# Sinkhorn column peaks: from the exponential's bias into matmuls of 256 columns

### What is the reference?

```python
for _ in range(5):
    la = la - logsumexp(la, axis=-1, keepdims=True)
    la = la - logsumexp(la, axis=-2, keepdims=True)
la = la - 0.5 * (logsumexp(la, axis=-1, keepdims=True) + logsumexp(la, axis=-2, keepdims=True))
attn = exp(la)
out = jnp.einsum('bhij,bhjd->bhid', attn, v)      # 128 sequences of 128 tokens, 4 heads of 16
```

### What was edited?

The peaks `cmax` are added into the second half too, by two matmuls per unit, each 256 columns wide: the identity is the weight and the peaks, broadcast along the row, are what moves. The exponential of the second half then needs no bias of its own, so one instruction takes the four sequences of a unit. The order lists of ScalarE, VectorE and TensorE are changed beside it.

```diff
@@ ScalarE, exp
-                        for ji, (t, peaks) in enumerate(((k_ij, rmax), (k_ji, cmax))):
-                            for i in range(2):
-                                for m in range(2):
-                                    ins = e.activation(t[parity][:, h, 4 * half + 2 * i + m, :],
-                                                       pair_rows(n, m, ji)[:, i * S:(i + 1) * S], ACT.Exp,
-                                                       bias=peaks[:, n % 2, m, i:i + 1],
-                                                       accum_out=row_sums[:, h, 4 * half + 2 * i + m:4 * half + 2 * i + m + 1] if ji == 0 else None)
+                        for i in range(2):
+                            for m in range(2):
+                                b = 4 * half + 2 * i + m
+                                e.activation(k_ij[parity][:, h, b, :], pair_rows(n, m, 0)[:, i * S:(i + 1) * S], ACT.Exp,
+                                             bias=rmax[:, n % 2, m, i:i + 1], accum_out=row_sums[:, h, b:b + 1])
+                        ins = e.activation(k_ji[parity][:, h, 4 * half:4 * half + 4, :].rearrange(
+                            "p (i m) t -> p m i t", m=2), both_rows(n, 1), ACT.Exp)
                         ins.then_inc(s.exped, 1)
@@ ScalarE, step
-                    square("x", k - 2)
                     exp(k + 1, 1 - par, 2)
                     rows_out(k, 5)
+                    square("x", k - 2)
                     exp(k + 1, 1 - par, 3)
+                    square("a", k + 2)
                     rows_out(k, 6)
-                    square("a", k + 2)
...
                     exp(k + 1, 1 - par, 5)
+                    square("e", k - 2)
                     rows_out(k, 8)
-                    square("e", k - 2)
...
                     copy_z(k + 2)
+                    exp(k + 1, 1 - par, 7)
                     high(k - 2)
-                    exp(k + 1, 1 - par, 7)
                     rows_out(k, 10)
@@ VectorE, step (further lists change in the same manner)
                     largest(k + 1, 0, s.scored, 0, rmax, s.rmaxed)
+                    average_attended(k - 2)
+                    largest(k + 1, 1, s.scored, 0, rmax, s.rmaxed)
                     largest(k + 1, 0, s.rowed, 1, cmax, s.cmaxed)
-                    average_attended(k - 2)
                     factor(k, 2)
                     variance("f", k + 2)
-                    largest(k + 1, 1, s.scored, 0, rmax, s.rmaxed)
                     largest(k + 1, 1, s.rowed, 1, cmax, s.cmaxed)
...
@@ TensorE, shift
                         e.wait_ge(ready, G(k) * UNITS + n + 1)
+                        if along:
+                            for m in range(2):
+                                e.matmul(pair_rows(n, m, 1), one_ident[:], bcast(peaks[:, n % 2, m], S),
+                                         start=False, stop=True, skip_group_check=True)
                         for m in range(2):
                             for i in range(2):
@@ TensorE, step
                     score(k + 1, 0)
                     turn(k, 1)
+                    score(k + 1, 1)
                     product(k, par, 2)
                     shift(k + 1, 0, rmax, s.rmaxed, 0, s.rowed)
                     weigh(k - 1, 1 - par)
                     turn(k, 2)
+                    shift(k + 1, 1, rmax, s.rmaxed, 0, s.rowed)
                     shift(k + 1, 0, cmax, s.cmaxed, 1, s.coled)
-                    score(k + 1, 1)
                     product(k, par, 3)
-                    shift(k + 1, 1, rmax, s.rmaxed, 0, s.rowed)
                     back(k - 1)
...
                     turn(k, 6)
+                    score(k + 1, 5)
                     shift(k + 1, 4, cmax, s.cmaxed, 1, s.coled)
-                    score(k + 1, 5)
```

More of the change, by code:

```diff
@@ L1605, in step @@
                     pick_first(k - 3)
+                    attended(k - 1)
                     largest(k + 1, 2, s.scored, 0, rmax, s.rmaxed)
-                    attended(k - 1)
                     largest(k + 1, 2, s.rowed, 1, cmax, s.cmaxed)
                     factor(k, 4)
+                    affine(k + 2)
                     largest(k + 1, 3, s.scored, 0, rmax, s.rmaxed)
-                    affine(k + 2)
-                    variance("x", k - 2)
                     largest(k + 1, 3, s.rowed, 1, cmax, s.cmaxed)
@@ L1615, in step @@
                     average_prepared(k + 2)
+                    result(k - 1)
                     largest(k + 1, 4, s.scored, 0, rmax, s.rmaxed)
-                    result(k - 1)
+                    variance("x", k - 2)
                     largest(k + 1, 4, s.rowed, 1, cmax, s.cmaxed)
@@ L1624, in step @@
                     factor(k, 7)
+                    largest(k + 1, 6, s.scored, 0, rmax, s.rmaxed)
                     average_experts(k - 2)
-                    largest(k + 1, 6, s.scored, 0, rmax, s.rmaxed)
                     largest(k + 1, 6, s.rowed, 1, cmax, s.cmaxed)
@@ L1630, in step @@
                     largest(k + 1, 7, s.scored, 0, rmax, s.rmaxed)
-                    gates(k - 3)
                     largest(k + 1, 7, s.rowed, 1, cmax, s.cmaxed)
                     factor(k, 9)
+                    gates(k - 3)
                     router(k - 2)
```

### What does the profiler show before the change?

One profiled execution on the slowest core, in us unless ns is written; L12 is line 12 of the kernel. 1 busy time (PEld: TensorE's weight loads), 2 busy tenths in 40 slices (PEclk: granted clock), 3 DMA queues, 4 the chain that ended last, 5 costly groups with the idle time before them and its releaser, 6 DMA issues. The chain is left out here.

```text
span 3732.2 us, 139557 instructions
## 1 busy us (share of the span) xinstructions
PE 3470.1 (93%) x50593; PEld 2230.0 (60%) x50593; DVE 2540.5 (68%) x4872; ACT 2795.3 (75%) x6343; POOL 2174.2 (58%) x3042
## 2 busy tenths in 40 slices
PE   5999999999999999999999998499999996799999
PEld 3566656665666566656666665278888885344443
DVE  5888878888888788878888886346666764322222
ACT  2788888888888888888888887466666663466665
POOL 3777767776777677767777775135555554233333
PEclk8999999999999999999999999699999998799999
DMA  3333333333333333333333331000000000233332
GB/s 101 100 90 90 94 87 90 91 92 93 91 91 92 88 91 90 93 87 91 90 92 92 91 90 53 1 3 3 3 3 3 3 3 2 63 72 69 79 73 56
DMA packets 247585, 250.57 MB, mean 67 GB/s; under 512 B 42320, under 2 KB 242384, under 8 KB 242896
## 3 DMA queue, kind: packets, MB, share of 16 engines
q1 hardware_dynamic: 247120, 244.29, 23.6%
HBM read 138.81 MB, written 105.38 MB: 65 GB/s over the span
## 5 line engine op out<-in xcount | busy, mean ns | idle before, releaser
L404 DVE TENSOR_REDUCE mx<-scores 128x8 bf16<-128x1024 f32 x768 | 935.3, 1218 | 184.9 <-PE scores L838 184.5
L414 DVE TENSOR_TENSOR biased<-scores,bias 128x512 f32<-128x512 f32 x768 | 525.3, 684 | 183.0 <-PE scores L850 182.9
L594 POOL TENSOR_TENSOR rstd<-var,minus_half 128x4 f32<-128x4 f32 x384 | 395.8, 1031 | 321.5 <-DVE var L476 320.2
L677 ACT ACTIVATE prob<-scores 128x512 f32<-128x512 f32 x768 | 457.9, 596 | 142.7 <-PE scores L856 140.1
L680 ACT ACTIVATE prob<-biased 128x512 f32<-128x512 f32 x768 | 482.0, 628 | 100.9 <-DVE biased L414 95.6
L873 PE MATMUL attended<-prob,v 128*32 128x128 f32 x12288 | 486.2, 279 | 26.6 <-issue 14.6
L850 PE MATMUL scores<-neg_ident,mx 128*128 128x128 bf16 x6144 | 476.9, 221 | 15.8 <-DVE mx L404 14.1
L2003 ACT ACTIVATE m_hid<-m_bank,m_b 128x512 f32<-128x512 f32 x512 | 324.0, 683 | 204.2 <-PE m_bank L1964 204.2
L856 PE MATMUL scores<-bias,ident 128*128 128x512 f16 x1536 | 459.6, 381 | 0.0
L850 PEld LDWEIGHTS scores<-neg_ident,mx 128*128 128x128 bf16 x6144 | 360.3, 98 | 117.5 <-DVE mx L404 47.5
L873 PEld LDWEIGHTS attended<-prob,v 128*32 128x32 f32 x12288 | 292.8, 109 | 189.0 <-issue 109.9
(11 more groups left out here) (267 smaller groups left out, 6920.5 us busy)
## 6 DMA issues: line engine op xcount, KB each, us to landing
q_image<-qt SPq DMA_DIRECT2D x768, 128.0 KB
left<-q_image SPq DMA_DIRECT2D x384, 128.0 KB, 2.1
right<-q_image SPq DMA_DIRECT2D x384, 128.0 KB, 2.2
m_gate_rows<-gates_dram SPq DMA_DIRECT2D x64, 512.0 KB, 6.2
out<-x_sb SPq DMA_DIRECT2D x8, 512.0 KB, 3.8
moe_w_sb<-moe_w SPq DMA_DIRECT2D x1, 1024.0 KB, 6.6
hid<-mlp SPq DMA_DIRECT2D x1, 768.0 KB, 4.7
bias<-c_bias SPq DMA_DIRECT2D x2, 256.0 KB, 3.0
```

Of the source, the lines that this page charges most:

```text
L404: e.tensor_reduce(mx[:, 2 * (pair % 2):2 * (pair % 2) + 2, :], pairs_ps[:, pair % 2].rearrange("p h (b t) -> p h b t", t=S), AX.X, ALU.max ...
L414: e.tensor_tensor(biased[:, pair % 2, :].rearrange("p (b t) -> p b t", t=S), score_ps[2 * pair % SBANKS][:].rearrange("p (b t) -> p b t", ...
L594: e.tensor_tensor(rstd[:], var[:], c.minus_half[:, 0:GB], ALU.pow).then_inc(rooted, 1)
L677: e.activation(prob[:, 2 * pair + 1, :], score_ps[(2 * pair + 1) % SBANKS][:], ACT.Exp, scale=SCALE).then_inc(s.exped, 1)
```

### How long did it take before?

| | |
|---|---|
| time, median of 3 | 3734.91 us |
| the profiled execution's own time | 3734.07 us |
| its span | 3732.2 us |
| PE (TensorE) busy | 3470.1 us, 93% |
| ACT (ScalarE) busy | 2795.3 us, 75% |
| DVE (VectorE) busy | 2540.5 us, 68% |
| POOL (GpSimd) busy | 2174.2 us, 58% |
| mean granted clock of TensorE | 0.974 of full speed |

### What was predicted before the run?

TensorE, busy 96.61 us of 100, was taken as the bound. Per round 2.0 us added less 1.0 us that comes back leaves 1.0 us, 16 us in 16 rounds: 3750 us forecast, range 3732 to 3768.

### Did it help?

New time over old: 1.0028, so close to no change.

The kernel after the change takes 3745.0 us (median of 12 runs, 3742.46 to 3747.41), beside 3734.76 us before (12 runs, 3731.36 to 3737.84): a ratio of 1.0028, 95% interval 1.0019 to 1.0037, so it is slower by about 10 us. The profiled execution took 3744.56 us, with a span of 3742.7 us and a mean granted clock of 0.974, as before.

A forecast was written before the change was run, and what follows sets the result against it.

The forecast's parts named there:

- 2.0 us of added work: Sinkhorn stage, each round: two matmuls of 256 columns per unit on TensorE, eight units at an estimated 0.25 us.
- 1.0 us that comes back: Each round: a filled 0.46 us gap, about 0.25 us of wait used, about 0.3 us saved at the last turn.
- TensorE is what ends last: Middle of the Sinkhorn stage: TensorE busy 96.61 us of 100, ScalarE 68.88, VectorE 70.94.
- The price of the added matmuls: TensorE, each unit: 512 more columns, as many as one shift of 0.33 us; estimated 0.25 us, 2.0 us per round.
- the 0.46 us gap ahead of the second product: TensorE waits there for VectorE; the second unit's scores, now standing ahead of that product, were to fill the 0.46 us.
- the last unit's addition falls into a wait: Ahead of the tenth product: the last unit's added matmuls fall into TensorE's wait, giving back about 0.25 us.
- the 0.62 us gap ahead of the last turn: TensorE waits there for ScalarE's copy; the shorter exponential and later cast were to save about 0.3 us of it.
- 1.0 us per round in 16 rounds: Sinkhorn stage: the net loss of 1.0 us in each of 16 rounds makes 16 us.
- The way to the other side: TensorE's idle nearly closed, matmuls only 0.1 us per unit: round 0.7 us shorter, 3724 us; chance of faster 0.15.
- the forecast's list of the gaps: TensorE's gaps inside a round: 0.62 us before the last turn and 0.46 us before the second product.

### Why was the prediction right?

The main cause of the slower time is that the change put two matmuls of 256 columns per unit on TensorE, the engine that ends last in this stage. Without them, all else kept, the kernel took 3719.24 us instead of 3745.0: they cost 25.8 us, and what the change gives elsewhere is about 15 us (the kernel before, run beside it, took 3733.99).

Below, the new form is the added matmuls with the single exponential, and the new order is the changed lists of the engines. A steady round is one of rounds 5 to 15, and a stretch such as product 10 to turn 10 is counted on TensorE from start to start. In a steady round the forecast had 2.0 us of added work and 1.0 us that comes back; the runs show 1.89 us and 0.71 us.

- **That TensorE is what ends last, and that work moved to it from ScalarE costs time.** Right. TensorE was busy 96.6 us in 100 before, ScalarE 68.9. ScalarE's share fell to 57.6 and the kernel got slower. The new form with all lists in the old order took 3748.7 us, slower than before by a ratio of 1.0041 (1.0026 to 1.0057).
- **The price of the added matmuls, estimated as 0.25 us per unit, 2.0 us per round.** Right: they hold TensorE 0.23 us, and a steady round without them is 1.89 us shorter. The Trainium skill, "TensorE: Matmul & The Clock Gate", section "Wait — 56ns, not 53.3ns?", gives the start-to-start time of back-to-back matmuls at the full clock as the columns over 2.4 GHz and about 2.5 ns; an estimate from it is 218 ns for two of 256 columns. The trace agrees (0.23 and 0.24 us, granted clock 1.00 there).
- **That the second unit's scores would fill the 0.46 us gap ahead of the second product.** Right in size with the new form: the gap went, and in the new order the stretches from turn 1 to product 2 and from turn 2 to turn 3 together take 5.08 us, where the old order with the same form takes 5.57, 0.49 us more. Other shifts moved in these stretches too, so the scores alone are not shown to give it.
- **That the last unit's addition falls into a wait, 0.25 us.** Right for the wait itself, which the last line of the timeline below shows as 0.48 us: turn 9 to product 10 takes 1.08 us before and 1.07 us with the added matmuls, in the old order and the new. But in the new order the addition is paid for one stretch later: without the added matmuls product 10 to turn 10 takes 2.60 us, with them 2.81 us. The trace shows how: the last unit's exponentials start 1.16 us after the ninth turn instead of 0.94, and the last row copy, which stands behind them, 3.54 us after it instead of 3.32.
- **That the shorter exponential and the later cast save about 0.3 us of the 0.62 us gap ahead of the last turn.** This step was wrong. The cast was moved behind the exponential but is still ahead of the row copy, so the gap grew to 0.86 us and product 10 to turn 10 from 2.58 to 2.81 us. With the copy put ahead of the cast the gap closed to 0.40 us and a round took 0.46 us less. What the shorter exponential does give came elsewhere, too: 0.31 us ahead of the ninth turn, where the kernel before had a wait that the forecast had not seen.
- **That 1.0 us per round in 16 rounds makes 16 us.** The stage took 13.9 us more, and it is partly luck that this is so near: the loss of a round was put too low (1.18 us), the number of rounds that lose it too high. Rounds 5 to 15 together lost 12.9 us and what follows them 1.7 us, but the first four gained 0.7 us. The first two of these, with no products yet in the first, took 86.9 us instead of 88.7; a wait of TensorE there for an exponential fell from 3.3 to 2.3 us. The next two lost 1.1 us. The whole kernel took only 10.2 us more, with the forecast at 15. In the profiled executions 3.4 us of the stage's loss are missing from the whole; they lie ahead of the stage and behind it, in code that did not change, and why is not shown.
- **The way to the other side, that the shorter ScalarE work and the order close nearly all idle time and the matmuls cost only 0.1 us per unit.** It fell on both halves: the matmuls cost 0.236 us per unit, and without them a steady round takes 44.88 us, 0.71 us less than before and not 1.5.

The new order is no gain by itself. Put on the old form it took 3759.98 us, a ratio of 1.0077 (1.0061 to 1.0092), and its steady round is 1.30 us longer than before. The trace shows one cause at the eighth turn, where a square stands ahead of a row copy that then comes behind four long exponentials; for the other turns this is argued. Beside the new form the order makes the steady round 0.15 us longer (46.62 to 46.77) and the first four rounds 1.9 us shorter in sum, and the whole stage as long (776.0 us in the old order, 776.1 in the new). The medians of the two are 3748.7 and 3745.0 us, with intervals that overlap: no gain of the order beside the new form is shown.

Why the wait ahead of the ninth turn was overlooked shows in TensorE's timeline before, which has no idle mark there. The last line is the tenth product with its wait of 0.48 us, which the forecast's list of the gaps left out:

```profile
2871.32 0.61 PE L1737 MATMUL a_bank<-ident,a_z_front 128*128 128x128 f32 x4
2872.06 0.33 PE L1693 MATMUL a_bank<-ident,a_rows 128*128 128x128 f32 x1
...
2873.15 1.95 PE L1680 MATMUL a_bank<-xt,a_vb 128*32 128x128 f32 x64 [0.48 <-DVE a_vb L1527]
```

From start to start the four matmuls of the first line take 0.74 us, after the change 0.45 us (2876.40 to 2876.85): 0.3 us was waiting, over half of it covered by the modelled end of the matmuls (2871.93) and the rest, 0.13 us, left without a mark. The turn starts when ScalarE's row copy, behind four exponentials of 128x128, has ended (2872.01; its line stands at the end of this text). The Trainium skill, "Perfetto Trace Analysis", section "Identifying the Most-Contended Engine", says that the busy time of matmuls is a poor measure of how close a kernel is to TensorE's limit. This trace agrees so far: TensorE counts as busy in over half of 0.3 us in which it waited.

### What carries over to other kernels?

Work that moves from an engine with slack to the one that ends last costs its full issue time there (here 0.23 us a unit), and what it frees elsewhere comes back only at the places where the full engine waited for the other. An order of instructions belongs to the durations it was made for: the same lists made the kernel 26 us slower with the longer exponentials (19 us in the profiled execution) and showed neither gain nor loss over the whole stage beside the shorter one, and one cast ahead of one copy was worth 0.46 us in each round. Read the cost of pipelined matmuls, and the waits between them, from start to start, in steady rounds, and count the rounds that are not steady apart.

### What did the runs show of the hardware?

Two matmuls of 256 columns hold TensorE as long as four of 128: 0.23 us (2854.45 to 2854.68) against 0.22 us for the shift of four, at a granted clock of 1.00. Here their width saves instructions, not engine time. The shift of four in TensorE's timeline after, from its start to the next group's:

```profile
2845.28 0.39 PE L1671 MATMUL a_units<-neg_ident,a_rmax 128*128 128x128 bf16 x4
2845.50 0.38 PE L1667 MATMUL a_units<-a_cmax,neg_ident 128*128 128x256 bf16 x2
```

On ScalarE four exponentials of 128x128 with a bias of their own take 1.00 us from the first one's start to the next instruction's (ScalarE's timeline before):

```profile
2870.69 1.15 ACT L1332 ACTIVATE a_k_ji<-a_units,a_cmax 128x128 f32<-128x128 f32 x4
2871.69 0.32 ACT L1341 ACTIVATE a_rows<-a_bank 128x128 f32<-128x128 f32 x1
```

and one of 128x512 takes 0.48 to 0.55 us, so merging four gives half their time back.
